# Expert layer of a decoder: gate and up products with the weights as the stationary operand, no turn of the gated value, low half taken on GpSimd

**Trace summary.** How to read it: one execution, slowest core, us unless ns; L and a number is a source line. 1 busy time by engine, 2 the same in 40 slices (tenths; PEclk the granted TensorE clock), 3 DMA queues, 4 the chain that set the end, 5 groups by cost and what they waited for, 6 DMA issues and landing times.

```text
span 699.7 us, 12908 instructions
## 1 busy us (share of the span) xinstructions
PE 555.7 (79%) x3216; PEld 298.5 (43%) x3217; DVE 476.1 (68%) x1334; ACT 328.5 (47%) x707; POOL 345.5 (49%) x455
## 2 busy tenths in 40 slices
PE   1896979698787988978797689887798999999910
PEld 0575535233253443434253326553454555555500
DVE  4677556956667574858566657867776677777696
ACT  3852743567675666666565142522233333333331
POOL 4765530635466667576757422445532333333363
PEclk9998989779999798999899869999899999999975
DMA  9902000058001011010001112334763533333398
GB/s 311 313 25 24 0 5 0 2 188 268 1 6 54 8 40 27 28 35 27 35 16 47 59 21 59 92 95 103 180 155 83 86 84 71 81 86 93 96 379 296
DMA packets 93415, 62.61 MB, mean 89 GB/s; under 512 B 68338, under 2 KB 78710, under 8 KB 93240
## 3 DMA queue, kind: packets, MB, share of 16 engines
q1 hardware_dynamic: 85352, 44.12, 23.6%
q0 software_dynamic: 6864, 16.86, 7.3%
q10 hardware_dynamic: 1152, 1.06, 0.5%
HBM read 27.97 MB, written 25.56 MB: 77 GB/s over the span
## 4 chain that ended last, share of the span: by engine, by line
PE 32%; SPq 20%; DVE 16%; issue 13%; ACT 7%; another core or an unknown queue 4%; DMA 3%; POOL 3%; DVEq 0%; ACTq 0%; POOLq 0%
SPq L416 9%; PE bank L1155 7%; SPq L417 4%; PE bank L1171 4%; PE bank L969 4%; SPq L412 4%; DVE AR L1560 2%; PE bank L958 2%; ACT AR L803 2%; DVE X L1881 2%; PE bank L996 2%; PE bank L1185 2%; PE bank L1016 2%; DMA X<-in_x 2%
## 5 line engine op out<-in xcount | busy, mean ns | idle before, releaser
L665 POOL DMA_INDIRECT y_rows<-AR,CST x79 | 77.1, 976 | 146.8 <-ACT AR L904 132.8
L893 ACT ACTIVATE AR<-AR 128x256 f32<-128x256 f32 x79 | 32.9, 417 | 146.9 <-DVE AR L1789 97.5
L543 POOL TENSOR_TENSOR W<-STG,W 128x512 f16<-128x512 f32 (+1 forms) x48 | 55.5, 1159 | 69.4 <-ACT W L706 67.5
L622 POOL DMA_INDIRECT xs_rows<-AR,SLOT x64 | 63.3, 988 | 34.6 <-issue 18.4
L1560 DVE RECIPROCAL AR<-bank 128x512 f32<-128x512 f32 x16 | 53.7, 3357 | 27.1 <-PE bank L1155 25.7
L803 ACT ACTIVATE AR<-bank 104x1024 f32<-104x1024 f32 (+1 forms) x48 | 49.0, 1020 | 47.8 <-remote 28.5
L1548 DVE TENSOR_REDUCE MX<-bank 128x8 f32<-128x616 f32 x64 | 48.6, 796 | 28.4 <-PE bank L1104 15.1
L1805 DVE TENSOR_TENSOR AR<-bank,AR 128x256 f16<-128x256 f32 x79 | 33.6, 425 | 33.6 <-ACT AR L897 26.9
L1789 DVE TENSOR_SCALAR AR<-bank 128x256 f32<-128x256 f32 x79 | 33.3, 422 | 28.7 <-PE bank L1296 25.8
L1155 PE MATMUL bank<-AR,VCUR 104*32 104x512 f32 (+1 forms) x256 | 39.3, 719 | 15.5 <-issue 8.2
L1303 PE MATMUL bank<-ID,AR 128*128 128x128 f32 x158 | 32.8, 289 | 19.0 <-DVE AR L1800 14.7
(11 more groups left out here) (249 smaller groups left out, 1411.8 us busy)
## 6 DMA issues: line engine op xcount, KB each, us to landing
W<-in_wexp SPq DMA_DIRECT2D x16, 768.0 KB, 5.1
W<-y_rows SPq DMA_DIRECT2D x8, 1024.0 KB, 14.6
X<-in_x SPq DMA_DIRECT2D x4, 1024.0 KB, 11.9
out<-X SPq DMA_DIRECT2D x8, 512.0 KB, 8.6
CST<-in_cst SPq DMA_DIRECT2D x1, 1309.0 KB, 8.4
CST<-xs_rows SPq DMA_DIRECT2D x79, 1.0 KB
y_rows<-AR,CST POOLq DMA_INDIRECT x79
xs_rows<-STG SPq DMA_DIRECT2D x9, 129.0 KB
```

Source lines behind the costliest of these rows:

```text
L543: pool.tensor_tensor(w[:, 1], STG[:, q], w[:, 0], ALU.subtract).then_inc(s["w_split"], 1)
L622: pool.indirect_dma_start(xs_rows, bass.IndirectOffsetOnAxis(ap=SLOT[:, par, k, j:j + 1], axis=0), RB[:, par, j, :], None, bounds_check=XS ...
L665: pool.indirect_dma_start(y_rows, bass.IndirectOffsetOnAxis(ap=NIX[:, k:k + 1], axis=0), CY[:, k, :], None, bounds_check=TOPK * NTOK - 1, ...
```

**Old kernel.**

| | before |
|---|---|
| median time | 700.18 us |
| profiled execution, its own time | 701.49 us |
| its span in the trace | 699.7 us |
| TensorE busy | 555.7 us (79%) |
| VectorE busy | 476.1 us (68%) |
| ScalarE busy | 328.5 us (47%) |
| GpSimd busy | 345.5 us (49%) |
| mean granted TensorE clock | 0.913 |

**Computes.**

```python
logits = xt @ Wg.T + bg
top_vals, top_idx = jax.lax.top_k(logits, TOPK)
rw = softmax(top_vals)
cw = einsum('tk,tke->te', rw, one_hot(top_idx))
gu = einsum('th,ehf->tef', xt, Wgu) + bgu
gate, up = minimum(gu[..., ::2], LIMIT), clip(gu[..., 1::2], -LIMIT, LIMIT)
gated = (up + 1.0) * gate * sigmoid(gate * ALPHA)
out_e = einsum('tef,efh->teh', gated, Wd) + bd
out = einsum('teh,te->th', out_e, cw)
x = x + out
```

**Modification.**

`c_gu` swaps the operands. The weight blocks (128 features x 128 outputs) are loaded into the array and the 128 tokens stream, so that one product of 7 matmuls with 512 columns becomes 4 products of 7 matmuls with 128 columns, and the result stands with the hidden features on the partitions. `c_tg`, the two fp32 turns of each step, is gone. `c_gh` on ScalarE reads the gated value from SBUF and not from a bank, and `c_gl`, the subtraction that leaves the low half, moves from VectorE to GpSimd. The order on TensorE is now gu(n+2), down(n), where it was turn(n+1), down(n), gu(n+3); the scatter of step n-2 stands ahead of the low half of step n on GpSimd, and the routing scatters of the early steps come three steps later.

```diff
             def c_gu(n, k, t, e):
-                q = k % 2
                 pe.wait_ge(XTIN[k], 16 * (t + 1))
-                pe.matmul(GUP[q], selector(n), BEX[:, 0:F], start=True, stop=False)
-                for c in range(DC):
-                    pe.matmul(GUP[q], XTS[k][:, c], w_at(e, c * 2 * PW + LOW, F), start=False, stop=False)
-                    pe.matmul(GUP[q], XTS[k][:, c], w_at(e, c * 2 * PW, F), start=False, stop=False)
-                for c in range(DC):
-                    mm = pe.matmul(GUP[q], XTS[k][:, 2 + c], w_at(e, c * 2 * PW, F), start=False,
-                                   stop=(c == DC - 1))
+                if not isinstance(n, int) or n >= 2:
+                    pe.wait_ge(s["cu_r"], n - 1)
+                for f in range(F // P):
+                    o = GUP[k % 2][:, f * P:(f + 1) * P]
+                    pe.matmul(o, BEX[:, f * P:(f + 1) * P], selector(n), start=True, stop=False)
+                    for c in range(DC):
+                        at = c * 2 * PW + f * P
+                        pe.matmul(o, w_at(e, at + LOW, P), XTS[k][:, c], start=False, stop=False)
+                        pe.matmul(o, w_at(e, at, P), XTS[k][:, c], start=False, stop=False)
+                        mm = pe.matmul(o, w_at(e, at, P), XTS[k][:, 2 + c], start=False, stop=(c == DC - 1))
                 mm.then_inc(s["cgu_mm"], 1)
-
-            def c_tg(n, q):
-                pe.wait_ge(s["cgd_r"], n + 1)
-                for c in range(DC):
-                    mm = pe.transpose(GTP[q][:, c * P:(c + 1) * P], CGD[:, q, c * P:(c + 1) * P], ID32[:, :])
-                mm.then_inc(s["ctg_mm"], 1)
...
                 four = pe.value_load(QUAD[0:1, ds(t, 1)], min_val=0, max_val=NEXP ** 4 - 1)
-                c_tg(n + 1, 1)
+                c_gu(n + 2, (k + 2) % IN, u + (k + 2) // IN, four // NEXP ** 2 % NEXP)
                 c_down(n, 0, four % NEXP)
-                c_gu(n + 3, (k + 3) % IN, u + (k + 3) // IN, four // NEXP ** 2 % NEXP)
-                c_tg(n + 2, 0)
+                c_gu(n + 3, (k + 3) % IN, u + (k + 3) // IN, four // NEXP ** 3)
                 c_down(n + 1, 1, four // NEXP % NEXP)
-                c_gu(n + 4, k, u + 1, four // NEXP ** 3)
...
+            def c_gl(n, q):
+                pool.wait_ge(s["cgh_r"], n + 1).then_inc(s["pool_past"], 1)
+                pool.tensor_tensor(GL[:, q].rearrange("p c t -> p (c t)"), CGD[:, q],
+                                   GH[:, q].rearrange("p c t -> p (c t)"), ALU.subtract).then_inc(s["cgl_r"], 1)
+
             for n in range(EARLY):
-                y_scatter(n, n % IN)
+                if n >= 2:
+                    y_scatter(n - 2, (n - 2) % IN)
+                c_gl(n, n % 2)
...
             with pool.Fori(EARLY // IN, NSLOT // IN) as t:
                 for k in range(IN):
-                    y_scatter(t * IN + k, k)
+                    y_scatter(t * IN + (k - 2), (k - 2) % IN)
+                    c_gl(t * IN + k, k % 2)
...
             def c_gh(n, q):
-                act.wait_ge(s["ctg_mm"], n + 1)
-                act.activation(GH[:, q].rearrange("p c t -> p (c t)"), GTP[q][:, 0:E], ACT.Copy)\
+                act.wait_ge(s["cgd_r"], n + 1)
+                act.activation(GH[:, q].rearrange("p c t -> p (c t)"), CGD[:, q], ACT.Copy)\
                     .then_inc(s["cgh_r"], 1)
...
-            def c_gl(n, q):
-                dve.wait_ge(s["cgh_r"], n + 1)
-                dve.tensor_tensor(GL[:, q].rearrange("p c t -> p (c t)"), GTP[q][:, 0:E],
-                                  GH[:, q].rearrange("p c t -> p (c t)"), ALU.subtract).then_inc(s["cgl_r"], 1)
```

More of the change, by code:

```diff
@@ L293, in build_decoder @@
         MXQ = [MXP, WKP]
-        GUP, GTP, YP = [MXB[:, 0], MXB[:, 1]], [NUM, DEN], [WA, WB]
+        GUP, YP = [MXB[:, 0], MXB[:, 1]], [WA, WB]
         def cst_w(c0, n, c):
@@ L320, in build_decoder @@
         names += """c_tab c_tabe c_mm quad_s c_cp eb_r pad_r cgu_mm cg_r cu_r ctanh_r ct1_r cgd_r
-            ctg_mm cgh_r cgl_r cd_mm cy_r nix_r f_s f_w f_r f_p""".split()
+            cgh_r cgl_r cd_mm cy_r nix_r f_s f_w f_r f_p""".split()
         names += """act_past pool_past dve_past""".split()
@@ L667, in y_scatter @@
                     bounds_check=TOPK * NTOK - 1, oob_is_err=False).then_inc(YSC[k], 16)
+            def c_gl(n, q):
+                pool.wait_ge(s["cgh_r"], n + 1).then_inc(s["pool_past"], 1)
+                pool.tensor_tensor(GL[:, q].rearrange("p c t -> p (c t)"), CGD[:, q],
+                                   GH[:, q].rearrange("p c t -> p (c t)"), ALU.subtract).then_inc(s["cgl_r"], 1)
             for n in range(EARLY):
-                y_scatter(n, n % IN)
-                if n == 1:
+                if n >= 2:
+                    y_scatter(n - 2, (n - 2) % IN)
+                c_gl(n, n % 2)
+                if n == 3:
                     root3(GROUPS - 1)
-                if n == 4:
+                if n == 7:
                     low_rows(GROUPS - 1, 1)
-                if 9 <= n < 9 + GT * TOPK:
-                    scatter(GROUPS - 2, 0, n - 9, n - 8)
-                if 17 <= n < 23:
+                if 12 <= n < 12 + GT * TOPK:
+                    scatter(GROUPS - 2, 0, n - 12, n - 11)
+                if 20 <= n < 26:
                     at = (0, 2, 3, 4, 6, 7, 8)
-                    scatter(GROUPS - 1, 1, at[n - 17], at[n - 16])
+                    scatter(GROUPS - 1, 1, at[n - 20], at[n - 19])
             with pool.Fori(EARLY // IN, NSLOT // IN) as t:
                 for k in range(IN):
-                    y_scatter(t * IN + k, k)
+                    y_scatter(t * IN + (k - 2), (k - 2) % IN)
+                    c_gl(t * IN + k, k % 2)
             for n in range(NSLOT // IN * IN, NSLOT):
+                y_scatter(n - 2, (n - 2) % IN)
+                c_gl(n, n % 2)
+            for n in range(NSLOT - 2, NSLOT):
                 y_scatter(n, n % IN)
@@ L904, in c_y @@
                 act.activation(CY[:, k], YP[k % 2][:, 0:D], ACT.Copy, scale=1.0 / YS).then_inc(s["cy_r"], 1)
[L906 to L909, removed]
+            for n in range(EARLY):
                 c_tanh(n, n % 2)
-                c_gh(n - 1, (n - 1) % 2)
-                c_y(n - 2, (n - 2) % IN, (n - 2) // IN)
+                if n >= 2:
+                    c_y(n - 2, (n - 2) % IN, (n - 2) // IN)
+                c_gh(n, n % 2)
                 if n == 5:
@@ L933, in _ @@
                     c_tanh(t * IN + k, k % 2)
-                    c_gh(t * IN + (k - 1), (k - 1) % 2)
                     c_y(t * IN + (k - 2), (k - 2) % IN, t if k >= 2 else t - 1)
+                    c_gh(t * IN + k, k % 2)
             for n in range(NSLOT // IN * IN, NSLOT):
                 c_tanh(n, n % 2)
-                c_gh(n - 1, (n - 1) % 2)
                 c_y(n - 2, (n - 2) % IN, (n - 2) // IN)
-            c_gh(NSLOT - 1, (NSLOT - 1) % 2)
+                c_gh(n, n % 2)
             for n in range(NSLOT - 2, NSLOT):
@@ L1322, in _ @@
             s2_out(GROUPS - 1, SC)
-            c_tg(0, 0)
-            c_gu(2, 2, 0, expert(2))
             def steps(n, t, k, u):
                 four = pe.value_load(QUAD[0:1, ds(t, 1)], min_val=0, max_val=NEXP ** 4 - 1)
-                c_tg(n + 1, 1)
+                c_gu(n + 2, (k + 2) % IN, u + (k + 2) // IN, four // NEXP ** 2 % NEXP)
                 c_down(n, 0, four % NEXP)
-                c_gu(n + 3, (k + 3) % IN, u + (k + 3) // IN, four // NEXP ** 2 % NEXP)
-                c_tg(n + 2, 0)
+                c_gu(n + 3, (k + 3) % IN, u + (k + 3) // IN, four // NEXP ** 3)
                 c_down(n + 1, 1, four // NEXP % NEXP)
-                c_gu(n + 4, k, u + 1, four // NEXP ** 3)
             steps(0, 0, 0, 0)
@@ L1350, in _ @@
                     tables(TAB1_STEPS + TAB2_STEPS, SC[0][:, 0:P], SC[1][0:1, 0:2 * P], SC[1][0:2 * NEXP, 2 * P:3 * P])
-                if t == 6:
-                    pe.wait_ge(s["c_cp"], 4)
                 steps(t * IN + 4, t * 2 + 2, 0, t + 1)
@@ L1355, in _ @@
                     last_turn(0)
+            pe.wait_ge(s["c_cp"], 4)
             with pe.Fori(7, (NSLOT - 7) // IN) as t:
@@ L1358, in _ @@
                 steps(t * IN + 4, t * 2 + 2, 0, t + 1)
[L1359 to L1369, removed]
+            for n in range(NSLOT - 3, NSLOT):
+                c_gu(n, n % IN, n // IN, expert(n))
+                c_down(n - 2, n % 2, expert(n - 2))
+            for n in range(NSLOT - 2, NSLOT):
+                c_down(n, n % 2, expert(n))
         @block.vector
@@ L1713, in copies @@
                 a0, a1 = n0 // 2, n1 // 2
-                b0, b1 = (0, a1 - 1) if first else (a0 - 1, a1 - 1)
-                c0, c1 = (0, a1 - 2) if first else (a0 - 2, a1 - 2)
+                c0, c1 = (0, a1 - 1) if first else (a0 - 1, a1 - 1)
                 dve.scalar_tensor_tensor(out=PAIR[0:1, P + a0:P + a1], in0=odd[:, a0:a1, 1], scalar=float(NEXP),
[L1717 to L1720, removed]
```

(16 more changed lines are left out.)

**Effect.** The kernel now needs 6.3% more time.

The changed kernel took 744.06 us (median of 10 runs, 739.91 to 747.82), against 700.34 us for the kernel before on the same chip (10 runs). The ratio is 1.0632, 95% interval 1.0591 to 1.0674: slower by 6.3%, outside the range that was given.

What follows compares the result with a forecast made beforehand. The prediction took SyncE's queue, 2.78 us a step, to bound the loop, with TensorE behind it at about 2.5 us. Its sum was 700.2 - 1 (loop) - 6 (early steps) = 693 us, 8 times in 10 between 681 and 716 us.

Steps and rivals of the forecast that it cites:

- The loop is already at the pace of SyncE's queue.: Loop of 44 expert steps: SyncE issues a turned load every 2.78 us, untouched by the change; gain at most 1 us.
- 28 x 0.057 = 1.6 us.: Gate and up product: 28 weight loads at 0.057 us each should hide, taking 1.6 us where about 1.5 us was spent.
- TensorE's need of 2.5 us a step: Loop of expert steps: TensorE needs about 2.5 us a step after the change, below SyncE's 2.78 us.
- 10 us in the early steps, of which I count some two thirds.: First 32 steps: each loses 0.3 us of TensorE work, 10 us in all, of which 6 us counted as gain.
- The rival: Gate and up product: register-addressed load and matmul pairs take 0.088 us, about 732 us; slower by over 2% given 0.27.
- The longer chain over ScalarE and GpSimd: Early steps: it stays in order, one reason to count only some two thirds of 10 us; no size of its own.

**Why the prediction was wrong.**

The prediction was 693 us, 681 to 716 us, and the kernel took 744.06 us. The main cause: the instruction stream of TensorE became the bound. With the weights as the stationary operand in blocks of 128 x 128, one gate and up product has 28 short matmuls instead of 7 long ones, and 16 register operations of 46 ns instead of 4, each computing the address of a weight block from the expert number. The stream brought such an operation with its load and matmul every 0.13 us, and the array works off a matmul in 0.056 us, so the array waits. A product took 2.32 us on average in place of the 1.6 us forecast, a step of the loop 3.72 us in place of 2.8 us.

The number that shows it: with the addresses fixed (the kernel then takes every product from the weights of one expert), and all 28 matmuls, 28 loads, waits and the order left as they were, the product took 1.57 us and the kernel 694.75 us, 0.9922 of the time before against 1.0632 for the changed kernel. With a register address that chose only between two experts it was back at 1.0648.

- **"The loop is already at the pace of SyncE's queue."** Right. The loop took 122.3 us before, and 121.7 to 124.1 us in each of the three kernels in which TensorE's stream was relieved, whatever TensorE then saved. So there was nothing to win in the loop, as forecast.
- **"28 x 0.057 = 1.6 us."** The time of one gate and up product, from 28 matmuls at the pace of four weight loads. This is the step that failed, and with it TensorE's need of 2.5 us a step. As a price of the array it was right: 0.056 us a matmul and 1.57 us a product with fixed addresses. But it was read from four loads with fixed addresses, and in the changed kernel 24 of the 28 weight blocks stand at a register address, 16 of them at a new one. The product took 2.32 us on average. In the trace a matmul with a new address started up to 0.15 us after the one before it, and one that used the same block again 0.06 us. The register operations were in the trace of the kernel before, 46 ns each, hidden behind matmuls of 512 columns that started 0.21 us apart; I counted columns and loads but no instructions.
- **A second part of the same loss** was not foreseen at all. Once the stream is the slower side it can't run ahead, and what it does alone lies open: the load of the expert numbers (0.30 us), its arithmetic (0.16 us), the waits and, every second time, the branch left TensorE idle ahead of a product once in two steps, for 1.03 us or about 0.6 us in turn, 0.41 us a step on average. In 100 us of the loop that is 11.6 us, against 1.1 us in the kernel before. With 8 register operations a product in place of 16 it was 3.1 us, and the loop, back at the pace of SyncE's queue, took 124.1 us against 123.1 us with none.
- **"10 us in the early steps, of which I count some two thirds."** The size was right, but only for a kernel whose stream keeps up. The forecast was a gain of 6 us there: with fixed addresses the first 32 steps took 106.9 us against 113.5 us before, 6.6 us less, and the whole kernel gained 0.8%. In the changed kernel the slower stream took it all back and more (116.3 us).
- **The rival** named register addresses and a price of 0.088 us a matmul, about 732 us. It had the right place. Its mechanism of a load that isn't hidden was wrong, and its price, 28 x 0.088 = 2.5 us, came near the product's 2.32 us by chance: the four loads that it was read from have fixed addresses and ran at a granted clock of 0.50 (137.5 to 140 us), while the loop runs at 1.00. The open 0.41 us a step was missing, which made its time too low.
- **The longer chain over ScalarE and GpSimd** cost nothing in the loop. With the low half back on VectorE the loop took 159.7 us against 160.0 us, though the kernel took some 8 us more outside the loop, which stays unexplained. With the product's operands swapped back, the turn left out and the chain kept, the kernel took 692.65 us.

The Trainium skill, "TensorE: Matmul & The Clock Gate", section "Back-to-back issue gap", gives about 81 ns as the sustained pace of load and matmul pairs of 128 columns, and about 56 ns for matmuls without that budget. By the first figure an estimate of the product would have been 28 x 0.081 = 2.3 us, close to the 2.32 us that came. But the trace here doesn't bear it out as a cost of the loads: 28 pairs in a row ran at 0.056 us each with fixed addresses, at a granted clock of 1.00, and the measurement decides.

**What to carry to other kernels.**

Before matmuls are cut into shorter ones, count what the engine's instruction stream has to do per matmul, register operations for run-time addresses above all, and compare it with the time the array needs for one; a price from a short burst with fixed addresses holds for the array alone. Idle time marked "issue" on an engine that waits for nobody, with starts that alternate between two gaps, is the sign of it. The remedy to try first is fewer distinct register addresses per matmul: here half as many gave back the whole loss, though in a kernel that took the low halves of the weights from one fixed expert. A kernel that computes the layer with fewer register operations was not built.

**What was not expected of the hardware.**

- The cost of the register operations has a threshold. With none in a product of 28 matmuls the product took 1.58 us on average, with 8 it took 1.66 us and with 16 it took 2.32 us. The loop of 44 steps took 123.1, 124.1 and 160.0 us; SyncE's queue hides a part of the difference between the first two.
- Loads of 128 x 128 16-bit weights were fully hidden behind matmuls of 128 columns, 28 in a row, at 0.056 us each, though the trace books every load at 98 ns.
- TensorE's busy time fell while it became the bound: 117.5 us of 123 us before, 107.7 us after.
